# Three eight-product units before the first seven-product unit, and other homes for a few late tiles

### What does this kernel compute?

```
ln(v)   = (v - mean(v)) / sqrt(mean((v - mean(v))**2))
h1, h2  = leaky(ln(x1 @ W1.T)), leaky(ln(x2 @ W1.T))     # W1: 256 x 5120
h1, h2  = leaky(ln(h1 @ W2.T)), leaky(ln(h2 @ W2.T))     # W2: 64 x 256
h       = leaky(ln(concat(h1, h2) @ W3.T))               # W3: 8 x 128
y       = h @ W4.T                                       # W4: 1 x 8
```

### What does the change do?

Group 0 now begins with three eight-product units, the second of them (new kind H) in the T buffers, and then has three SEE, two SE and SEEL instead of four SEE, one SE and SEEL. The loads, casts and subtractions of the first units are issued in the order of that plan. At the end of group 0, VectorE's subtractions stand between the adds that drain the accumulators. The four blocks of h1 are placed in stage in another order, so the first copy goes to columns of w_mid and the other three blocks to columns of the raw weights. In group 1 the last square and the outputs of layer 2 go to xs_raw, whose data are used up by then; the wait for the leaky ReLU before the last square is gone, and the sum of squares comes ahead of variance2.

```diff
-ORDER = ("EE" + "SEE" * 4 + "SE" + "SEEL", "FE" + "SE" * 8 + "D")
+ORDER = ("EHE" + "SEE" * 3 + "SE" * 2 + "SEEL", "FE" + "SE" * 8 + "D")
...
-                elif kind == "L":
+                elif kind in "HL":
                     wanted = [("T", pair, 0, (0, 1)), ("T", pair, 1, (0, 1))]
...
-        h1 = stage[:, 0:4 * NC].rearrange("p (b m n) -> p b m n", b=B, m=M)
+        h1 = [[stage[:, (3 - b - 2 * m) * NC:(4 - b - 2 * m) * NC] for m in range(M)] for b in range(B)]
...
-        a2 = [h1[:, b, 1, 0:T * P] for b in range(B)]
-        sq2 = [h1[:, b, 1, T * P:2 * T * P] for b in range(B)]
+        a2 = ([h1[b][1][:, 0:T * P] for b in range(B)], [xs_raw[:, 1, b * NC:b * NC + T * P] for b in range(B)])
+        sq2 = ([h1[b][1][:, T * P:] for b in range(B)], [xs_raw[:, 1, b * NC + T * P:(b + 1) * NC] for b in range(B)])
+        sq1_last = xs_raw[:, 0, 0:NC]
...
             load_half(3)
-            load_seven(0)
             load_w_after(UNITS[0])
             load_halves(UNITS[0], 1)
             load_halves(UNITS[0], 2)
+            load_seven(0)
+            load_w_after(UNITS[1])
+            load_halves(UNITS[1], 0)
+            load_halves(UNITS[1], 1)
             load_seven(1)
-            load_w_after(UNITS[1])
+            load_w_after(UNITS[2])
+            load_halves(UNITS[2], 0)
+            load_halves(UNITS[2], 1)
...
             def layer2_end(g, b):
                 act.wait_ge(h2_summed, B * g + b + 1)
-                act.wait_ge(sq1_summed, B * g + b + 1)
+                if g == 0:
+                    act.wait_ge(sq1_summed, B * g + b + 1)
...
-            start_w(UNITS[1])
+            for u in UNITS[1:2]:
+                start_w(u)
+                hi(u, u.parts[0])
+                hi(u, u.parts[1])
+            start_w(UNITS[2])
...
                     seven_into(g, 0)
                     seven_into(g, 1)
                     w_lo(es[2])
+                    lo(es[1], es[1].parts[0])
                     seven_into(g, 2)
                     seven_into(g, 3)
-                    for k in range(2):
-                        for u in es[1:3]:
-                            lo(u, u.parts[k])
+                    lo(es[2], es[2].parts[0])
+                    lo(es[1], es[1].parts[1])
+                    lo(es[2], es[2].parts[1])
...
                 elif i == 0:
                     lo(es[1], es[1].parts[0])
                     lo(es[1], es[1].parts[1])
+                    w_lo(es[2])
+                    lo(es[2], es[2].parts[0])
+                    lo(es[2], es[2].parts[1])
                     sums(n)
                     lo(n, n.parts[0])
...
-            dve.wait_ge(a1_ready, M * B * GROUPS)
-            dve.scalar_tensor_tensor(out=h1[:, 1, 1, :], in0=h1[:, 1, 1, :], scalar=1.0 / N1, in1=h1[:, 1, 1, :],
+            dve.scalar_tensor_tensor(out=sq1_last, in0=h1[1][1], scalar=1.0 / N1, in1=h1[1][1],
                                      op0=ALU.mult, op1=ALU.mult).then_inc(sq1_ready, 1)
+            sum_squares(g, 1, sq1_last)
             dve.wait_ge(var2_summed, B * g + 1)
             variance2(2, 0, 1, var2_ps(g, 0, 1))
-            sum_squares(g, 1)
```

More of the change, by code:

```diff
@@ L34 @@
 E_RING = 4
-W23_UNIT = 6
-ORDER = ("EE" + "SEE" * 4 + "SE" + "SEEL", "FE" + "SE" * 8 + "D")
+W23_UNIT = 7
+ORDER = ("EHE" + "SEE" * 3 + "SE" * 2 + "SEEL", "FE" + "SE" * 8 + "D")
 P1, P2, P3, P4, P5, P6, P7, Q = range(8)
@@ L175, in rec_kernel @@
         w_mid = stage[:, 3 * NC:5 * NC]
-        h1 = stage[:, 0:4 * NC].rearrange("p (b m n) -> p b m n", b=B, m=M)
+        h1 = [[stage[:, (3 - b - 2 * m) * NC:(4 - b - 2 * m) * NC] for m in range(M)] for b in range(B)]
         a1 = x_sum[:].rearrange("p (b m n) -> p b m n", b=B, m=M)
-        sq1_sum = [h1[:, b, 0, :] for b in range(B)]
-        a2 = [h1[:, b, 1, 0:T * P] for b in range(B)]
-        sq2 = [h1[:, b, 1, T * P:2 * T * P] for b in range(B)]
+        sq1_sum = [h1[b][0] for b in range(B)]
+        a2 = ([h1[b][1][:, 0:T * P] for b in range(B)], [xs_raw[:, 1, b * NC:b * NC + T * P] for b in range(B)])
+        sq2 = ([h1[b][1][:, T * P:] for b in range(B)], [xs_raw[:, 1, b * NC + T * P:(b + 1) * NC] for b in range(B)])
+        sq1_last = xs_raw[:, 0, 0:NC]
         w_mean = sb("w_mean", [P, PAIRS, 2])
@@ L373, in _ @@
                     load_w_after(n)
-                for j, u in enumerate(es[1:], 1):
+                for j, u in enumerate(es[1:] if es[0].n else [], 1):
                     if j > 1:
@@ L380, in _ @@
                             load_seven(n.nth + S_RING)
-                if n and (len(es) == 1 or crosses(es)):
+                if n and (len(es) == 1 or crosses(es) or es[0].n == 0):
                     load_seven(n.nth + S_RING)
@@ L483, in copy_p1 @@
                 if g == 0:
-                    act.wait_ge(w_lo_ready, w_pieces(FIRST[-2]))
-                act.copy(h1[:, 0, 0, :], acc[:, P1, :]).then_inc(p1_copied, 1)
+                    act.wait_ge(w_lo_ready, w_pieces(last_seven(g)))
+                act.copy(h1[0][0], acc[:, P1, :]).then_inc(p1_copied, 1)
             def leak1(g, b, m):
                 act.wait_ge(drained, 5 * g + 2 + 2 * b + m)
-                act.activation(a1[:, b, m, :], h1[:, b, m, :], ACT.Prelu, alpha=LEAK).then_inc(a1_ready, 1)
+                act.activation(a1[:, b, m, :], h1[b][m], ACT.Prelu, alpha=LEAK).then_inc(a1_ready, 1)
             def layer1_end(g):
@@ L500, in square1 @@
                 act.wait_ge(a1_ready, M * (B * g + b) + m + 1)
-                act.activation(h1[:, b, m, :], h1[:, b, m, :], ACT.Square, scale=N1 ** -0.5).then_inc(sq1_ready, 1)
+                act.activation(h1[b][m], h1[b][m], ACT.Square, scale=N1 ** -0.5).then_inc(sq1_ready, 1)
             def layer2_end(g, b):
                 act.wait_ge(h2_summed, B * g + b + 1)
-                act.wait_ge(sq1_summed, B * g + b + 1)
-                act.activation(sq2[b], h2_ps[b], ACT.Square, scale=N2 ** -0.5).then_inc(sq2_ready, 1)
-                act.activation(a2[b], h2_ps[b], ACT.Prelu, alpha=LEAK).then_inc(a2_ready, 1)
+                if g == 0:
+                    act.wait_ge(sq1_summed, B * g + b + 1)
+                act.activation(sq2[g][b], h2_ps[b], ACT.Square, scale=N2 ** -0.5).then_inc(sq2_ready, 1)
+                act.activation(a2[g][b], h2_ps[b], ACT.Prelu, alpha=LEAK).then_inc(a2_ready, 1)
             u = UNITS[0]
@@ L541, in _ @@
                 else:
-                    if i:
-                        hi(n, n.parts[0])
-                    for j, u in enumerate(es[1:], 1):
+                    if i == 0:
+                        hi(es[2], es[2].parts[0])
+                        hi(es[2], es[2].parts[1])
+                        start_w(n)
+                    hi(n, n.parts[0])
+                    for j, u in enumerate(es[1:] if i else [], 1):
                         if j > 1:
@@ L547, in _ @@
                         hi(u, u.parts[0])
-                        if i == 0:
-                            start_w(n)
-                        elif j == 1:
+                        if j == 1:
                             end_w(n)
@@ L670, in seven_into @@
                     dve.wait_ge(p1_copied, g + 1)
-                    dve.tensor_tensor(h1[:, 1, 1, :], h1[:, 0, 0, :], acc[:, P6, :], ALU.add).then_inc(h1_step, 1)
+                    if g == 0:
+                        dve.wait_ge(w_lo_ready, w_pieces(FIRST[-2]))
+                    dve.tensor_tensor(h1[1][1], h1[0][0], acc[:, P6, :], ALU.add).then_inc(h1_step, 1)
                 if k == 1:
                     dve.wait_ge(h1_step, 2 * g + 1)
-                    dve.tensor_tensor(h1[:, 1, 0, :], h1[:, 1, 1, :], acc[:, P5, :], ALU.add)
+                    dve.tensor_tensor(h1[1][0], h1[1][1], acc[:, P5, :], ALU.add)
                 if k == 2:
@@ L677, in seven_into @@
                         dve.wait_ge(w_lo_ready, w_pieces(FIRST[-1]))
-                    dve.tensor_tensor(h1[:, 0, 1, :], h1[:, 1, 1, :], acc[:, P7, :], ALU.add).then_inc(h1_step, 1)
+                    dve.tensor_tensor(h1[0][1], h1[1][1], acc[:, P7, :], ALU.add).then_inc(h1_step, 1)
                 if k == 3:
                     dve.wait_ge(h1_step, 2 * g + 2)
-                    dve.tensor_tensor(h1[:, 1, 1, :], h1[:, 0, 1, :], acc[:, P5, :], ALU.add).then_inc(drained, 1)
+                    dve.tensor_tensor(h1[1][1], h1[0][1], acc[:, P5, :], ALU.add).then_inc(drained, 1)
             def eight_into(g, b, m):
@@ L686, in eight_into, with sum_squares @@
                 dve.wait_ge(block_done, 4 * g + 2 * b + m + 1)
-                dve.tensor_tensor(h1[:, b, m, :], acc[:, E_BANK[b][m], :], h1[:, b, m, :],
+                dve.tensor_tensor(h1[b][m], acc[:, E_BANK[b][m], :], h1[b][m],
                                   ALU.subtract if b else ALU.add).then_inc(drained, 1)
-            def sum_squares(g, b):
+            def sum_squares(g, b, second=None):
                 dve.wait_ge(sq1_ready, M * (B * g + b + 1))
```

(7 more changed lines are left out.)

### What does the profiler show before the change?

The page is one execution under the profiler, slowest core; times in us unless marked ns, Lnnn a source line. Parts: engine busy times, 40 slices in busy tenths (PEclk is TensorE's granted clock), DMA queues, the critical chain, the costliest instruction groups (busy, mean ns, idle before and its releaser), DMA issues.

```text
span 240.2 us, 2896 instructions
## 1 busy us (share of the span) xinstructions
PE 229.5 (96%) x1022; PEld 184.9 (77%) x1022; DVE 195.6 (81%) x250; ACT 152.2 (63%) x239; POOL 8.3 (3%) x16
## 2 busy tenths in 40 slices
PE   7987999999999999989999999999999999999982
PEld 2865888888888788868778887888888888888762
DVE  1779989889799999795669499999988999676234
ACT  6869799595994968683666426646546767242620
POOL 1000000000000000000000410000000000000023
PEclk9997999999999999999999999999999999999985
DMA  5999967687778687528524436588685504310000
GB/s 189 405 416 406 326 198 271 241 293 235 236 266 294 179 266 252 199 86 316 197 87 151 164 124 216 190 297 285 202 289 189 175 14 161 103 72 4 0 0 1
DMA packets 13550, 47.99 MB, mean 200 GB/s; under 512 B 1888, under 2 KB 2272, under 8 KB 11744
## 3 DMA queue, kind: packets, MB, share of 16 engines
q1 hardware_dynamic: 13536, 47.81, 57.5%
HBM read 47.80 MB, written 0.00 MB: 199 GB/s over the span
## 4 chain that ended last, share of the span: by engine, by line
PE 75%; DVE 11%; ACT 7%; issue 2%; DMA 2%; POOL 1%; SPq 1%; POOLq 0%; DVEq 0%; ACTq 0%
PE acc L845 71%; DVE xe_lo L587 3%; ACT xe_hi L479 3%; PE acc L976 2%; DMA xe_raw<-x 2%; ACT unused L433 1%; PE acc L964 1%; ACT xt_hi L479 1%; DVE we_lo L604 1%; DVE x_sum L640 1%; DVE xt_lo L587 1%; DVE ws_lo L595 1%; DVE xr_lo L587 1%; PE acc L984 1%; DVE x_sum L645 1%
## 5 line engine op out<-in xcount | busy, mean ns | idle before, releaser
L479 ACT CAST xe_hi<-xe_raw 128x1024 fp32r<-128x1024 f32 (+1 forms) x49 | 50.2, 1027 | 33.5 <-PE acc L845 27.9
L587 DVE TENSOR_TENSOR xe_lo<-xe_raw,xe_hi 128x1024 fp32r<-128x1024 f32 (+1 forms) x49 | 58.0, 1198 | 15.5 <-ACT xe_hi L479 15.3
L845 PE MATMUL acc<-xe_lo,we_hi 128*128 128x512 f32 x176 | 68.9, 391 | 0.8 <-DVE xe_lo L587 0.8
L845 PE MATMUL acc<-xe_hi,we_lo 128*128 128x512 f32 x176 | 68.6, 390 | 0.0
L845 PE MATMUL acc<-xe_hi,we_hi 128*128 128x512 f32 x176 | 48.3, 391 | 0.3 <-PE acc L845 0.3
L845 PEld LDWEIGHTS acc<-xe_lo,we_hi 128*128 128x128 f32 x176 | 33.0, 188 | 8.8 <-issue 2.1
L845 PEld LDWEIGHTS acc<-xe_hi,we_hi 128*128 128x128 f32 x176 | 32.9, 188 | 7.4 <-issue 0.7
L845 PEld LDWEIGHTS acc<-xe_hi,we_lo 128*128 128x128 f32 x176 | 33.0, 188 | 6.8
L479 ACT CAST xt_hi<-x_sum 128x2048 fp32r<-128x2048 f32 x14 | 26.7, 1910 | 16.1 <-DVE x_sum L650 16.1
L587 DVE TENSOR_TENSOR xt_lo<-x_sum,xt_hi 128x2048 fp32r<-128x2048 f32 x14 | 32.0, 2286 | 1.9 <-ACT xt_hi L479 1.9
L479 ACT CAST xr_hi<-xs_raw 128x1536 fp32r<-128x1536 f32 x14 | 20.7, 1478 | 6.6 <-PE acc L845 6.2
(11 more groups left out here) (87 smaller groups left out, 263.2 us busy)
## 6 DMA issues: line engine op xcount, KB each, us to landing
xe_raw<-x SPq DMA_DIRECT2D x51, 512.0 KB, 4.3
xs_raw<-x SPq DMA_DIRECT2D x14, 1024.0 KB, 5.1
stage<-w SPq DMA_DIRECT2D x21, 256.0 KB, 4.8
xe_raw<-x SPq DMA_DIRECT2D x2, 256.0 KB, 3.6
stage<-w SPq DMA_DIRECT2D x2, 128.0 KB, 2.7
w_raw<-w SPq DMA_DIRECT2D x1, 64.0 KB, 3.8
w_sb<-w SPq DMA_DIRECT2D x1, 8.0 KB, 3.7
w_sb<-w SPq DMA_DIRECT2D x1, 16.0 KB, 3.9
```

The lines of the kernel that those rows point to most:

```text
L479: act.copy(hi_of(u, part), raw_of(u, part)).then_inc(hi_ready[part.buffer], 1)
L587: dve.tensor_tensor(lo_of(u, part), raw_of(u, part), hi_of(u, part).bitcast(F32), ALU.subtract)\
L845: return pe.matmul(acc[:, bank, :], w, x, start=first, stop=True, skip_group_check=True)
```

### How long did it take before?

| | before |
|---|---|
| runs | 240.85 us median (240.16 to 242.06) |
| profiled execution | 241.95 us, span 240.2 us |
| TensorE (PE) busy | 229.5 us, 96% |
| VectorE (DVE) busy | 195.6 us, 81% |
| ScalarE (ACT) busy | 152.2 us, 63% |
| DMA | 47.99 MB, mean 200 GB/s |
| longest waits of TensorE | 1.3 us for ws_lo, 1.3 us for the first zeros, 1.0 us for the sum of squares, 0.9 us for ws_hi, 0.8 us for xe_lo |
| chain that ended last | PE 75%, DVE 11%, ACT 7% |

### Did it help?

Run time went down by 1.0%.

The changed kernel takes 238.04 us (median of 4 runs, 237.75 to 238.91) against 240.85 us before: a ratio of 0.9897 with a 95% interval of 0.9867 to 0.9927. The forecast was 236.9 us with a range of 235.2 to 238.9 us. The gain is 2.8 us by the medians, 2.5 us by the ratio, where 3.9 us was forecast.

A forecast was written before the change was run, and what follows sets the result against it. The prediction took TensorE to set the time, in one chain of matmuls from 20.41 us on. Its terms, 4.1 - 1.5 + 0.4 + 0.9 = 3.9 us of gain, gave 236.9 us, range 235.2 to 238.9 us.

The forecast's parts named there:

- The start: Group 0, 10 to 30 us: eight-product unit ahead of VectorE's chain wins at most 4.1 us, less 1.5 us of new waiting.
- the lower clock from 20 to 30 us: Group 0's start: 35 matmuls at granted clock 0.83 where 44 would fit; no lower clock expected after, counted within the 4.1 us.
- The end of group 0: TensorE's wait for xe_lo (resumes at 106.69 us) gets shorter as that subtraction precedes two of the adds: 0.4 us.
- The end of group 1: Last square in its own buffer: sum of squares ends about 0.9 us earlier, variance matmuls and all behind follow: 0.9 us.
- The strongest way to no gain: Before the sixth seven-product unit: TensorE stalls some 3 us, clock falls, 2 us more, 240.3 us; chance of within 1%: 0.15.

### Why the time was nearly right and its terms were not

The main cause of the gain of 2.8 us (240.85 to 238.04 us, ratio 0.9897) is that VectorE's serial work in group 0 gets to its end sooner. TensorE's better start is the smaller part of that. The order of the units with their loads, alone, gave a ratio of 0.9968 (interval 0.9940 to 0.9996) and brought the first matmul of group 1 from 117.22 to 116.45 us; the placing of h1's blocks and the earlier subtraction at the end of group 0, alone, gave 0.9953 and 116.21 us; the end of group 1, alone, gave 0.9968, with an interval that just reaches 1.

That the way to group 1 leads through VectorE shows in all traces alike. The first column is the start of VectorE's last subtraction ahead of the drain (the adds that empty the accumulators at the end of group 0), the second the first matmul of group 1:

| kernel | subtraction (us) | group 1 (us) | between (us) |
|---|---|---|---|
| before | 98.97 | 117.22 | 18.25 |
| before, end of group 1 changed | 98.93 | 117.21 | 18.28 |
| before, dummy matmuls in the waits | 98.80 | 117.09 | 18.29 |
| new order of the units alone | 98.21 | 116.45 | 18.24 |
| changed | 98.10 | 115.12 | 17.02 |
| changed, end of group 1 as before | 98.44 | 115.46 | 17.02 |
| changed, less work for VectorE | 96.99 | 114.05 | 17.06 |
| end of group 0 alone | 99.03 | 116.21 | 17.18 |

With the drain as it was 18.2 to 18.3 us follow that subtraction, with the new one 17.0 to 17.2 us, wherever it stands (in the last row the chain runs through TensorE by then). So of the 2.10 us that group 0 gives, 0.87 us come from the subtraction's earlier start and 1.23 us from the drain.

**The start was mis-sized.** The prediction said: TensorE lacks 18 matmuls between 10 and 30 us, 4.1 us, half through waits and half through the lower clock; a third eight-product unit ahead of the seven-product unit wins that back, and 1.5 us of it is lost again in waits for VectorE. The first half came true (89 matmuls in those 20 us instead of 70, and no lower clock). But the net was 0.8 us, not 2.6 us. TensorE's lead was spent waiting, because from 67.93 us to the subtraction that it waits for until 107.19 us VectorE works with hardly a break: 37.95 of the 40 us from 60 to 100 us, against 37.57 us before. After the same number of units TensorE was 2.92 us ahead at the fifth seven-product unit (81.46 us, 84.38 us before), 2.41 us at the sixth (92.17 and 94.58 us) and 1.55 us at the first unit behind it (97.79 and 99.34 us). At the first add of the drain VectorE can only be as early as its own work, and the casts of ScalarE that it needs, allow, and its stream gained 0.87 us up to there (98.10 us, 98.97 us before).

Two runs show that this is the cause. Dummy matmuls in the two waits of the kernel before kept the clock up and let 40 real matmuls run from 20 to 30 us instead of 35, and the time was the same: ratio 1.0000. Of a lead of 1.14 us at 25 us, 0.17 us was left at the second seven-product unit and 0.13 us when group 1 started, at 117.09 us. And with 6 us of VectorE's sums left out of group 0 of the changed kernel, its waits for ws_lo went, group 1 started 1.07 us sooner and the time fell to 236.26 us. So the lower clock from 20 to 30 us should not have been in the sum at all: another run with the old start kept its clock at 1.00 there and reached group 1 at 117.21 us.

The row that hinted at it was in the prediction. It had VectorE at 37.57 of 40 us, called TensorE the limit since it was busy all the while, and took only 1.5 of the 4.1 us off for it. A busy TensorE showed that VectorE kept up, not that it could go faster. The Trainium skill, "Perfetto Trace Analysis", section "Optimization Strategy", says that a kernel can have regimes in which the most-contended engine changes over time. The trace agrees: over the span TensorE is busy 96% and VectorE 83%, but in the last third of group 0, from 67.93 to 107.19 us, the chain that ends last runs through VectorE.

**The end of group 0 was under-sized**, 0.4 us where, alone, it gave 1.0 us in the trace and 1.1 us by the ratio. The prediction saw only that a subtraction now precedes two adds. It passed over the first copy of the drain, made by ScalarE: that copy went to columns of the raw weights, so it waited for the low part of a later unit's weights and started at 101.07 us, and VectorE stood idle 0.78 us for it (timeline before; the bracket is ScalarE's own wait, for the weights' low part):

```profile
101.07 0.58 ACT L485 COPY stage<-acc 128x512 f32<-128x512 f32 x1 [2.14 <-DVE we_lo L604]
```

In columns of w_mid it starts at 97.97 us in the changed kernel and VectorE's idle time there is 0.13 us. With this part alone TensorE's wait of 0.83 us for xe_lo at 106.69 us was gone, and the 0.30 us that it stands idle ahead of group 1 stayed.

**The end of group 1 came as forecast.** Said was 0.9 us, as the last square no longer waits for ScalarE's read. In every trace with this part the sum of squares starts 1.45 us behind the start of the last add, 2.33 to 2.34 us without it: 0.88 us. The time of that part alone fell by a ratio of 0.9968, 0.8 us, which is not clear of noise; the trace is the surer sign.

**The strongest way to no gain did not come in full.** It had TensorE outrun VectorE and stall 3 us ahead of the sixth seven-product unit, with a lower clock. TensorE did wait for ws_lo there, at the fifth and sixth unit, but 0.2 and 0.5 us, and the granted clock stayed at 1.00.

That 238.04 us lies in the range of 235.2 to 238.9 us is thus partly luck: a start taken 1.8 us too high by the ratio, and an end of group 0 taken some 0.6 us too low, which took back a third of that. What stays open: whether the second unit needed buffers of its own, or whether three units in the old buffers would have done as well, was not tried.

### What carries over to other kernels?

Before a wait of the busiest engine is put down as gain, ask which engine feeds it for the rest of the stage and how much idle time that engine has: an early lead is worth only what the feeder can follow. Filling such a wait with dummy work costs one run and shows whether time won there reaches the end. A copy at the head of a drain deserves a look at which buffer it is put in, as its wait can be for data that have nothing to do with it.

### What did the hardware show that was not expected?

TensorE's clock at the same place differs between runs whose code is the same up to there. After the same two waits of 0.9 and 1.3 us at the first seven-product unit, one run, the kernel before, had seven matmuls in a row at the lower level, 1.2 GHz (granted clock 0.50 from 20.4 to 23.6 us, 0.43 us from one matmul to the next instead of 0.227 us at 2.4 GHz), and two others had none. At the end of group 1 the last eight variance matmuls took 1.86 us in two of five runs with the old end and 1.05 us in the other three, in one of which the clock fell right behind them; they took 1.05 us in all three runs with the new end. Whether the shorter wait ahead of them keeps the clock up, or chance did, is not settled. Executions without a trace speak for chance: of ten of the kernel with the new end alone, three had a mean granted clock of 0.976 to 0.979, as low as the profiled execution before, 0.976, where the clock fell at both places; where it fell in those three is not known. The lower clock at the end makes up 1.2 of the 4.2 us between the two profiled executions, which is most of why their difference overstates the gain. The Trainium skill, "TensorE: Matmul & The Clock Gate", section "What's actually happening", says of the start of a kernel that the number of matmuls at the low clock varies from run to run; the traces here show the same in its middle and at its end.
